# Six of sixteen transfers per group issued by ScalarE, and one transpose placed between two VectorE operations in an attention kernel

**Profile.** The page is one execution under the profiler, slowest core; times in us unless marked ns, Lnnn a source line. Parts: engine busy times, 40 slices in busy tenths (PEclk is TensorE's granted clock), DMA queues, the critical chain, the costliest instruction groups (busy, mean ns, idle before and its releaser), DMA issues.

```text
span 920.3 us, 14479 instructions
## 1 busy us (share of the span) xinstructions
PE 836.1 (91%) x3789; PEld 670.6 (73%) x3789; DVE 800.9 (87%) x956; ACT 711.9 (77%) x1036; POOL 689.3 (75%) x327
## 2 busy tenths in 40 slices
PE   1067999999999999999999999999999999999986
PEld 1045878878787787777877777788787787877864
DVE  5689989989899989999989999999898999989971
ACT  3568878888788787888888878888888788878761
POOL 0015888878778788887878888888788888887874
PEclk9999999999999999999999999999999999999997
DMA  9907788988889788898888988888887888888784
GB/s 336 405 1 183 183 226 227 220 224 217 215 205 241 217 228 224 216 219 221 209 232 219 222 218 227 218 226 199 235 232 222 223 228 207 227 207 223 200 219 127
DMA packets 106685, 200.77 MB, mean 218 GB/s; under 512 B 28848, under 2 KB 62128, under 8 KB 106672
## 3 DMA queue, kind: packets, MB, share of 16 engines
q1 hardware_dynamic: 62400, 182.52, 72.3%
q10 hardware_dynamic: 44272, 18.10, 9.8%
HBM read 48.50 MB, written 17.83 MB: 72 GB/s over the span
## 4 chain that ended last, share of the span: by engine, by line
DVE 32%; PE 19%; DMA 17%; issue 13%; SPq 13%; ACT 3%; DVEq 1%; POOL 1%; ACTq 0%; POOLq 0%
DMA pt_raw<-turned 13%; DVE turned L529 13%; SPq L209 13%; DVE neg_max L518 11%; PE value_sums L679 8%; DMA turned<-in_x 4%; PE scores L655 3%; DVE value_sums L547 3%; PE scores L657 3%; PE scores L656 3%; DVE y_low L508 2%; DVE v_low L513 2%; ACT probs L420 1%; PE projected L640 1%; PE projected L633 1%
## 5 line engine op out<-in xcount | busy, mean ns | idle before, releaser
L287 POOL TENSOR_TENSOR pt_low<-pt_raw,pt_high 128x1024 fp32r<-128x1024 f32 x256 | 613.3, 2406 | 157.6 <-ACT pt_high L399 112.4
L420 ACT ACTIVATE probs<-scores,neg_max 128x1024 f32<-128x1024 f32 x256 | 285.8, 1116 | 149.3 <-DVE neg_max L518 148.6
L529 DVE STREAM_TRANSPOSE turned<-probs 128x1024 f32<-128x1024 f32 x256 | 314.9, 1230 | 59.3 <-DMA pt_raw<-turned 59.1
L518 DVE TENSOR_REDUCE neg_max<-scores 128x1 f32<-128x1024 f32 x256 | 306.7, 1198 | 2.5 <-PE scores L657 1.5
L399 ACT CAST pt_high<-pt_raw 128x1024 fp32r<-128x1024 f32 x256 | 266.3, 1041 | 16.9 <-DMA pt_raw<-turned 16.8
L655 PE MATMUL scores<-u_high,y_high 128*128 128x512 f32 x512 | 210.6, 411 | 13.6 <-DVE y_low L508 7.6
L657 PE MATMUL scores<-u_high,y_low 128*128 128x512 f32 x512 | 200.6, 392 | 0.0
L656 PE MATMUL scores<-u_low,y_high 128*128 128x512 f32 x512 | 200.1, 391 | 0.0
L679 PE MATMUL value_sums<-pt_high,v_high 128*128 128x512 f32 x512 | 140.0, 397 | 8.2 <-ACT pt_high L399 8.2
L679 PE MATMUL value_sums<-pt_high,v_low 128*128 128x512 f32 x512 | 137.5, 392 | 0.0
L679 PE MATMUL value_sums<-pt_low,v_high 128*128 128x512 f32 x512 | 136.6, 390 | 0.0
(11 more groups left out here) (68 smaller groups left out, 531.0 us busy)
## 6 DMA issues: line engine op xcount, KB each, us to landing
pt_raw<-turned SPq DMA_DIRECT2D x1024, 128.0 KB, 2.8
x_in<-in_x SPq DMA_DIRECT2D x32, 512.0 KB, 4.2
inv_rows<-inverses ACTq DMA_DIRECT2D x64, 256.0 KB, 5.3
out_dram<-x_in SPq DMA_DIRECT2D x32, 512.0 KB, 5.2
turned<-in_x SPq DMA_DIRECT2D x28, 512.0 KB, 7.6
inverses<-inv_blocks ACTq DMA_DIRECT2D x64, 16.0 KB, 2.3
w_in<-in_w_kqv ACTq DMA_DIRECT2D x1, 192.0 KB, 4.1
wp_in<-in_w_proj ACTq DMA_DIRECT2D x1, 64.0 KB, 5.8
```

What stands on the lines that cost most here:

```text
L287: nc.gpsimd.tensor_tensor(slab(pt_low[:, buf, a]), pt_raw[:, a, :], slab(pt_high[:, buf, a]).bitcast(F32), ALU.subtract).then_inc(pt_low_r ...
L420: nc.scalar.activation(probs[:, j % PROBS, :], scores[j % 2][:, :], ACT.Exp, bias=neg_max[:, s:s + 1], scale=1.0, accum_out=row_sum[:, s:s ...
L518: nc.vector.tensor_reduce(neg_max[:, j % SMALL:j % SMALL + 1], scores[j % 2][:, :], axis=AX.X, op=ALU.max, negate=True).then_inc(max_ready, 1)
L529: nc.vector.transpose(turned[:, buf, :, :, t, :].rearrange("p q m i -> p m q i"), probs[:, j % PROBS, :].rearrange("p (m q j) -> p m q j", ...
```

**Starting point.**

| | before |
|---|---|
| time, median of 3 runs | 922.37 us (921.6 to 926.3) |
| profiled execution, time / span | 922.13 us / 920.3 us |
| TensorE matmul busy | 836.1 us (91%) |
| TensorE weight loads busy | 670.6 us (73%) |
| VectorE busy | 800.9 us (87%) |
| ScalarE busy | 711.9 us (77%) |
| GpSimd busy | 689.3 us (75%) |
| DMA queue q1, share of 16 engines | 72.3% |
| DMA queue q10, share of 16 engines | 9.8% |
| `pt_raw<-turned`, 1024 transfers of 128 KB, issue to landing | 2.8 us |
| one 512-column matmul of values (L679), mean | 390 to 397 ns |

**Reference program.**

```python
t = (x - mean) * rsqrt(var + EPS) * gamma + beta      # mean, var over (b, h, w)
t = t.reshape(B, C, H * W).transpose(0, 2, 1)         # B=32, C=128, 1024 tokens
q, k, v = split(t @ W_kqv.T + b_kqv, 3, axis=-1)
attn = softmax(einsum('bnc,bmc->bnm', q, k) / sqrt(C))
o = einsum('bnm,bmc->bnc', attn, v) @ W_proj.T + b_proj
out = o.transpose(0, 2, 1).reshape(B, C, H, W) + x
```

**Patch.** SyncE no longer issues the moves of quarters 1 and 3 of slabs 0, 1 and 2. ScalarE issues these six per group, two after the exponential of steps 5, 6 and 7 of the group's count, behind the same two waits. On VectorE, `output` of a group now stands after the transpose of that step.

```diff
--- before.py
+++ after.py
@@ -32,6 +32,7 @@
 Y_STEPS, Y_HIGH_STEPS, Y_LOW_STEPS = (5, 6), (6, 7), (6, 2)
 SMALL = 8
 PROBS = 2
+ACT_MOVES_LAG, ACT_MOVES_SLABS, ACT_MOVES = 5, 3, (1, 3)
 XSLOTS = 4
 STAT_SLOTS = 7
 STAT_ROUNDS = (BATCHES - XSLOTS) // STAT_SLOTS
@@ -206,6 +207,8 @@
                 after(sp, pt_low_ready, (group - 1) * BLOCKS + a + 1 if not isinstance(group, int) or group else 0)
 
                 for q in (0, 2, 1, 3):
+                    if a < ACT_MOVES_SLABS and q in ACT_MOVES:
+                        continue
                     sp.dma_start(pt_raw[q * BLOCK:(q + 1) * BLOCK, a, :],
                                  turned[a * BLOCK:(a + 1) * BLOCK, buf, q].rearrange("p m t i -> p (m t i)"),
                                  ).then_inc(moved[a], 16)
@@ -398,6 +401,22 @@
                 act.wait_ge(moved[a], group * MOVE_COUNT + MOVE_COUNT)
                 nc.scalar.copy(pt_high[:, buf, a].rearrange("p m i -> p (m i)"), pt_raw[:, a, :]).then_inc(pt_high_ready, 1)
 
+            def act_moves(group, buf, a):
+
+                act.wait_ge(turned_ready, (group + 1) * GROUP)
+
+                after(act, pt_low_ready, (group - 1) * BLOCKS + a + 1 if not isinstance(group, int) or group else 0)
+                for q in ACT_MOVES:
+                    act.dma_start(pt_raw[q * BLOCK:(q + 1) * BLOCK, a, :],
+                                  turned[a * BLOCK:(a + 1) * BLOCK, buf, q].rearrange("p m t i -> p (m t i)"),
+                                  ).then_inc(moved[a], 16)
+
+            def lagged_act_moves(pair, j):
+                for a in range(ACT_MOVES_SLABS):
+                    event = lagged(pair, j, ACT_MOVES_LAG + a)
+                    if event:
+                        act_moves(event[0] * PAIR_GROUPS + event[1], event[1] % 2, a)
+
             def write_inverses(group, g):
 
                 act.wait_ge(inv_turned, group + 1)
@@ -433,6 +452,7 @@
                 if event:
                     read_inverses(event[0] * PAIR_GROUPS + event[1], event[1], event[0])
                 if j >= PAIR:
+                    lagged_act_moves(pair, j)
                     return
                 if r in V_HIGH_STEPS:
                     proj_high_part(batch + parity, BANKS + V_HIGH_STEPS.index(r), parity)
@@ -563,13 +584,13 @@
                 event = lagged(pair, j, OUT_LAG - 1)
                 if event:
                     scale_values(event[0] * PAIR_GROUPS + event[1], event[1])
-                    output(event[0] * PAIR_GROUPS + event[1], event[1], event[0])
-
                 if j > 0:
                     if j <= PAIR:
                         turn_blocks(pair * PAIR + (j - 1), pair * PAIR_GROUPS + (j - 1) // GROUP, j - 1)
                 elif not first:
                     turn_blocks((pair - 1) * PAIR + (PAIR - 1), (pair - 1) * PAIR_GROUPS + (PAIR_GROUPS - 1), PAIR - 1)
+                if event:
+                    output(event[0] * PAIR_GROUPS + event[1], event[1], event[0])
                 if j < PAIR:
                     if r in V_LOW_STEPS:
                         proj_low_part(batch + parity, BANKS + V_LOW_STEPS.index(r), parity)
```

**Predicted.** TensorE (floor 12.6 us) and VectorE (stalls about 1.05 us) were taken to bound the 13.19 us group. Half of TensorE's 0.6 us headroom, 0.3 x 62 groups = 19 us, gave about 904 us, range 888 to 925.

**Outcome.** Run time went down by 1.6%.

| | before | after |
|---|---|---|
| time, median of 6 runs | 922.6 us (921.15 to 926.3) | 908.61 us (906.08 to 913.16) |
| ratio after / before, 95% interval | | 0.9838 (0.9805 to 0.9872) |
| profiled execution, time / span | 922.13 / 920.3 us | 910.96 / 909.1 us |
| VectorE's transposes waiting for moves | 59.1 us | 38.0 us |
| ScalarE's casts waiting for moves | 16.8 us | 77.9 us |

A forecast was written before the change was run, and what follows sets the result against it.

The forecast's parts named there:

- TensorE sets the floor at 12.6 us a group: Steady loop: 51 matmul spacings of 0.226 us plus 1.05 us make 12.6 of 13.19 us, leaving at most 0.6 us.
- half of the headroom: Steady loop: half of TensorE's 0.6 us a group is won, 0.3 x 62 groups = 19 us; TensorE then limits.
- With ten moves SyncE needs 7.2 us: SyncE's queue: at 0.72 us a move, sixteen fill 11.5 of 13.19 us a group; ten need 7.2 us.
- The last move lands 1 to 2 us sooner: End of a group's moves: slab 3 waits for GpSimd's low part, not the queue; last landing 1 to 2 us sooner.
- about what the stalls need: VectorE: the earlier landing about matches its stalls, about 1.05 us a group, from transposes awaiting moves and addition awaiting multiply.
- The transpose between multiply and addition covers the second wait: VectorE: the transpose covers the addition to x's wait for the multiply just ahead, 1.2 us in 104 us.
- Issues on ScalarE hide behind running instructions: ScalarE: six issues of some 0.65 us, 4 us a group, run behind other instructions; none counted on the path.
- The strongest way to a slower kernel: ScalarE: two thirds of issues exposed, busy 10.8 to 13.5 us a group, about 940 us; slower by over 0.5%: 0.16.

**Why the prediction was right in sign and near in size, and which steps missed.**

**The main cause.** VectorE, which held up TensorE, lost less time, in two places that add up. With the six moves given to ScalarE and VectorE's order left, the kernel took 914.3 against 924.0 us (ratio 0.9912): its transposes wait 36.6 instead of 59.1 us for moves out of the buffer they overwrite. With only the transpose put between multiply and addition it took 917.0 us (0.9915): from the multiply to the next row maximum, with transpose and addition in it, VectorE takes 2.39 instead of 2.71 us, 0.32 us a group. Together 908.6 against 922.6 us (0.9838), where the product of the halves is 0.9828. That VectorE held up TensorE shows in the weight loads of the projections, which start 0.12 to 0.13 us after VectorE has finished the low part that they wait for: between 200 and 800 us they waited 17.2 us in 32 places before, and 8.5 us in 10 after.

The steps of the prediction follow, each in short.

**"TensorE sets the floor at 12.6 us a group": right.** With the moves' bytes halved in the changed kernel, a group took 12.6 us. The kernel before took 13.1 us a group, the changed one 12.9: the headroom was 0.5 us, not 0.6, and 0.16 to 0.18 of it was taken where 0.3 was forecast. Between the two medians it is 14 us where 19 were forecast. The forecast took half of the headroom without a row that says why half, and its picture of SyncE was wrong, so that the size came near is in part luck.

**"With ten moves SyncE needs 7.2 us": missed.** They took 11 us: 16 moves in 17.52 us, 1.10 us each, against 0.72 before. The issue itself takes 0.59 us in both. SyncE's waits for GpSimd's low parts grew from 8.0 to 204.7 us over the span, 3.2 us a group: not only the last slab's moves wait for them, as the prediction had it, but those of the second and third slab as well (176 waits in 64 groups). Nor was SyncE's pace the larger part of what the transposes waited for: with sixteen half-sized moves on SyncE the queue kept its pace (24 in 17.20 us against 17.23), but the wait fell from 59.1 to 16.8 us and the time to 897.6 us. By the Trainium skill, "DMA: Bandwidth & Descriptors", section "Issuing engines are not separate DMA queues", starting DMAs from several engines saves only the sequencers' time, since all feed the same DMA engines. The trace agrees in that the DMA share hardly changed, 0.85 before and 0.86 after. The moves alone gave 0.9%; how much of that is the earlier issue of single moves, and how much the order in which the transfers are served, wasn't separated.

**"The last move lands 1 to 2 us sooner": missed; "about what the stalls need": nearer.** From the end of a group's last transpose to the landing of its last move it took 15.3 us before, 14.9 us with the moves alone and 15.1 us with the full change (means over groups 8 to 55): 0.3 to 0.4 us sooner. As some of the transposes come just too early for that landing, so little was enough: their wait fell from 59.1 to 38.0 us, 36% less, about 0.3 us a group.

**"The transpose between multiply and addition covers the second wait": right, and the prediction left out half of it.** The 0.17 to 0.23 us gap went away, and the addition itself took 0.71 instead of 0.75 us. I estimate the gain at 20 us over 64 groups from the 0.32 us a group; 10.6 us of it went back into waiting for moves when the moves stayed as they were.

**"Issues on ScalarE hide behind running instructions": mostly.** Two issues of 1.27 us together ran behind an exponential of 1.11 us. But ScalarE's casts had waits of 11.3 us in all that they didn't have before and that the profile gives to nobody; they fit issues standing ahead of them. They did no visible harm to the time: with the bytes halved, the kernel with ScalarE's issues and the new order took 0.9653 of before, the one without either 0.9712, and the intervals overlap.

**What the prediction had no term for.** ScalarE's casts need the moves, and these now come later: the casts' wait rose from 16.8 to 77.9 us (64.0 us of it for ScalarE's own moves). Two things came together and weren't separated. ScalarE issues its moves later: those of the second slab 6.2 us after the group's last transpose on average, where SyncE had issued that slab's by 4.6 us. And a move takes longer to land, 3.8 to 3.9 us against 2.8. So the second slab was complete 10.6 us after that transpose and not 7.3. The chain that ended last went from VectorE 32%, DMA 17% to VectorE 10%, DMA 23%, GpSimd 13%. Halving the bytes of the changed kernel brought the casts' wait to 7.3 us and the ratio from 0.9838 to 0.9653: some 17 us of the distance to TensorE's floor hang on the moves' bytes. That is the gain that the change left behind.

The strongest way to a slower kernel, exposed issues on ScalarE at about 940 us, didn't happen.

**What to carry to other kernels.**

When a queue looks full, divide its time into issues and waits before counting what a second queue will save: here ten issues took 11 us, not 7.2. Moving DMA issues to another engine can shorten the wait of one engine and start one on another, as the bytes stay and the other engine issues when its own program gets there. A run with half the bytes per transfer shows how much hangs on the bytes and how much on the queue. Two dependent short operations of one engine in a row cost a gap of about 0.2 us that an independent one between them fills (it stood in the trace of the kernel before and was gone with the transpose between). But the place of that operation matters: ahead of both instead of between them, it made the kernel 1.8% slower.

**What the runs showed of the hardware.**

- A DMA issue of about 0.6 us on ScalarE (median 613 ns, 590 ns on SyncE) ran while ScalarE's activation was executing: 438.72 to 439.99 us beside an exponential from 438.66 to 439.77 us.
- A move of 64 KB landed in 2.1 us (DMA share 0.53) and one of 128 KB in 2.8 us (0.85), medians, with all of them on one queue; with both queues in use, 128 KB took 3.9 us on SyncE and 3.8 us on ScalarE (0.86), and 64 KB 2.2 and 2.1 us (0.55).
- The addition that reads the multiply's result from PSUM took 0.75 us right behind it and 0.71 us with a transpose between.
